# Keeping the first layer's result of 34 of 49 chunks in SBUF instead of DRAM

### What is the reference?

```python
    agg = agg / jnp.clip(tot, 1e-08, None)[:, None]
    x = h + agg
    ...
    return (x - mu) / jnp.sqrt(var + LN_EPS) * gamma + beta     # first layer

    x = x + first_layer(h, ...)                                  # result of the first layer, "x_mid"
    h = jnp.maximum(_layernorm(x, axis=-1), 0.0)
    msg = h2[src, rel_type] * norm                               # h2: two matmuls per relation on h
    agg = jax.ops.segment_sum(msg, dst, num_segments=100000)
    x = x + jax.nn.relu(agg + bias2)
```

### What was edited?

The buffers that only stage one uses are allocated in a scope of their own, which is left before a new tile `x_res` is allocated, so that it may lie over them. It holds the 16 node rows of each of the last 34 chunks, and four rows more. Chunks are laid out from the end to the start, 16 rows apart, and each writes 20 rows, its four edge rows first: chunk b + 1's last four node rows overwrite chunk b's edge rows, after these have been read into `x2b`. Chunks 0 to 14 still go through `x2`, the DRAM tensor and back.

The buffers of the last pass that lay in stage one's memory move to `kept_in`, `ygam` and `t2`. The loads of `x_mid` for the first four chunks are issued ahead of the wait for the additions.

```diff
+RES = 34
...
+        with ExitStack() as stage_one:
+            def sb1(name, shape, dt=F32):
+                return stage_one.enter_context(nc.sbuf_tensor(name, shape, dt))
...
+        x_res = sb("x_res", [P, RES * NR + TILES, H])
+
+        def x_rows(b):
+            if b < NBLOCK - RES:
+                return x2[b % 2][:, :, :]
+            at = (NBLOCK - 1 - b) * NR
+            return x_res[:, at:at + G, :]
...
-        x_last = [v[:, 0:PC] for v in (kept_out[0], kept_out[1], xt[0], xt[1])]
+        x_last = [v[:, 0:PC] for v in (kept_in[0], kept_in[1], kept_in[2], ygam[:, :, :].rearrange("p r h -> p (r h)"))]
...
-        out_sb = [v[:, :, :].rearrange("p r h -> p (r h)") for v in (rl[0], rl[1], sqd[0], sqd[1])]
+        out_sb = [t2[k // 2][:, :, :].rearrange("p r w -> p (r w)")[:, k % 2 * PC:(k % 2 + 1) * PC] for k in range(SLOTS)]
...
                 sp.wait_ge(S["x2_done"], b + 1)
-                sp.dma_start(x_mid[b], x2[b % 2][:, TILES:G, :].rearrange("p r w -> p (r w)")).then_inc(x_stored[b % 2], 16)
+                if b < NBLOCK - RES:
+                    sp.dma_start(x_mid[b], x2[b % 2][:, TILES:G, :].rearrange("p r w -> p (r w)")).then_inc(x_stored[b % 2], 16)
                 if b + T2S < NBLOCK:
                     load_chunk(b + T2S)
-            sp.wait_ge(x_stored[0], 16 * uses(NBLOCK - 1, 2))
-            sp.wait_ge(x_stored[1], 16 * uses(NBLOCK - 2, 2))
+            for p in range(2):
+                sp.wait_ge(x_stored[p], 16 * ((NBLOCK - RES - 1 - p) // 2 + 1))
+
+            def load_mid(b):
+                if b < NBLOCK - RES:
+                    sp.dma_start(x_last[b % SLOTS][:, :], x_mid[b]).then_inc(last_in[b % SLOTS], 16)
+
+            for b in range(SLOTS):
+                load_mid(b)
             sp.wait_ge(S["added1"], 16 * COLS)
             for b in range(NBLOCK):
                 s = b % SLOTS
                 need(sp, S["out_done"], b - SLOTS + 1)
                 sp.dma_start(agg_last[s][:, :], agg1_chunks[b]).then_inc(last_in[s], 16)
-                sp.dma_start(x_last[s][:, :], x_mid[b]).then_inc(last_in[s], 16)
+                if b >= SLOTS:
+                    load_mid(b)
...
-                    need(dve, x_stored[b % 2], 16 * (b // 2))
-                    V.tensor_tensor(x2[b % 2][:, :, :], ygam[:, :, :], on[:, :, 0:H], ALU.add).then_inc(S["x2_done"], 1)
+                    if b < NBLOCK - RES:
+                        need(dve, x_stored[b % 2], 16 * (b // 2))
+                    V.tensor_tensor(x_rows(b), ygam[:, :, :], on[:, :, 0:H], ALU.add).then_inc(S["x2_done"], 1)
                     dve.wait_ge(S["x2_done"], b + 1)
-                    V.tensor_tensor(x2b[:, :, :], x2[b % 2][:, 0:TILES, :], each(beta_b[:, :], TILES), ALU.add).then_inc(S["x2b_done"], 1)
+                    V.tensor_tensor(x2b[:, :, :], x_rows(b)[:, 0:TILES, :], each(beta_b[:, :], TILES), ALU.add).then_inc(S["x2b_done"], 1)
...
             for b in range(NBLOCK):
                 s = b % SLOTS
-                dve.wait_ge(last_in[s], 32 * uses(b, SLOTS))
-                V.tensor_tensor(x_beta[b % 2][:, :, :], x_last[s][:, :].rearrange("p (r h) -> p r h", r=NR), each(beta_b[:, :], NR),
+                stored = (NBLOCK - RES - 1 - s) // SLOTS + 1
+                dve.wait_ge(last_in[s], 16 * uses(b, SLOTS) + 16 * min(uses(b, SLOTS), stored))
+                mid = x_last[s][:, :].rearrange("p (r h) -> p r h", r=NR) if b < NBLOCK - RES else x_rows(b)[:, TILES:G, :]
+                V.tensor_tensor(x_beta[b % 2][:, :, :], mid, each(beta_b[:, :], NR),
                                 ALU.add).then_inc(S["x_beta_done"], 1)
```

More of the change, by code:

```diff
@@ L105, in build @@
         ident = sb("ident", [P, P])
-        centre = sb("centre", [2 * H, 2 * H])
-        iota_type = sb("iota_type", [P, NTYPE])
-        iota_hi = sb("iota_hi", [P, NHI])
         iota_rel = sb("iota_rel", [P, NREL])
-        iota_lo = sb("iota_lo", [P, 2])
         upto = sb("upto", [P, BE])
-        bias_rows = sb("bias_rows", [P, NR, H])
-        half_pi = sb("half_pi", [P, 1])
         eps = sb("eps", [P, 1])
[L115 to L121, removed]
         gamma_b = sb("gamma_b", [P, H])
@@ L126, in build @@
         rw2_sb = sb("rw2_sb", [P, KC, HALF])
[L127 to L130, removed]
         src_all = sb("src_all", [P, COLS], I32)
         dst_all = sb("dst_all", [P, COLS], I32)
-        key_all = sb("key_all", [P, COLS], I32)
-        turn0_all = sb("turn0_all", [P, COLS])
         turn1_all = sb("turn1_all", [P, COLS])
-        hi_int = sb("hi_int", [P, COLS], I32)
-        hi_all = sb("hi_all", [P, COLS])
@@ L138, in build @@
-        zs_all = sb("zs_all", [P, COLS])
         norm_all = sb("norm_all", [P, COLS])
         rel_all = sb("rel_all", [P, COLS], I32)
[L141 to L148, removed]
@@ L149, in build @@
-        rows = pair_of(sb, "rows", [P, BE], I32)
[L150 to L156, removed]
-        same = pair_of(sb, "same", [P, WIN])
-        low_hot = sb("low_hot", [P, 2, BE], BF16)
-        rl = pair_of(sb, "rl", [P, NR, H])
-        sqd = pair_of(sb, "sqd", [P, NR, H])
@@ L161, in build @@
[L161 to L183, removed]
+        rows = pair_of(sb, "rows", [P, BE], I32)
+        same = pair_of(sb, "same", [P, WIN])
@@ L185, in build @@
         t2 = ring_of(sb, T2S, "t2", [P, G, XW])
         kept_in = ring_of(sb, T2S, "kept_in", [P, TILES * H + KEPT])
-        junk_l = t2[0][:, :, :].rearrange("p r w -> p (r w)")
-        junk_q = t2[1][:, :, :].rearrange("p r w -> p (r w)")
         asum = sb("asum", [P, TILES])
@@ L208, in build @@
         ygam = sb("ygam", [P, G, H])
-        sums = [v[:, :, :].rearrange("p r h -> p (r h)")[:, k * TILES * AW:(k + 1) * TILES * AW].rearrange("p (t w) -> p t w", w=AW)
-                for v in (u, y, ysq, ynrm, ygam) for k in range(4)][0:LAG]
         x2 = pair_of(sb, "x2", [P, G, H])
@@ L228, in build @@
         sums1 = ring_of(sb, LAG1, "sums1", [P, TILES, H])
+        junk_l = t2[0][:, :, :].rearrange("p r w -> p (r w)")
+        junk_q = t2[1][:, :, :].rearrange("p r w -> p (r w)")
+        sums = [v[:, :, :].rearrange("p r h -> p (r h)")[:, k * TILES * AW:(k + 1) * TILES * AW].rearrange("p (t w) -> p t w", w=AW)
+                for v in (u, y, ysq, ynrm, ygam) for k in range(4)][0:LAG]
+        with ExitStack() as stage_one:
+            def sb1(name, shape, dt=F32):
+                return stage_one.enter_context(nc.sbuf_tensor(name, shape, dt))
+            centre = sb1("centre", [2 * H, 2 * H])
+            iota_type = sb1("iota_type", [P, NTYPE])
+            iota_hi = sb1("iota_hi", [P, NHI])
+            iota_lo = sb1("iota_lo", [P, 2])
+            bias_rows = sb1("bias_rows", [P, NR, H])
+            half_pi = sb1("half_pi", [P, 1])
+            w1t_sb = sb1("w1t_sb", [RAD, H])
+            b1_sb = sb1("b1_sb", [P, 1])
+            w2b_sb = sb1("w2b_sb", [P, H])
+            embt_sb = sb1("embt_sb", [GEMB, NTYPE])
+            adaptt_sb = sb1("adaptt_sb", [GEMB, GEMB])
+            ada = sb1("ada", [GEMB, NTYPE])
+            q_sb = sb1("q_sb", [NTYPE, NTYPE])
+            dist_sb = sb1("dist_sb", [P, COLS])
+            cw_a = sb1("cw_a", [P, COLS])
+            cw_b = sb1("cw_b", [P, COLS])
+            cw_all = sb1("cw_all", [P, COLS])
+            key_all = sb1("key_all", [P, COLS], I32)
+            turn0_all = sb1("turn0_all", [P, COLS])
+            hi_int = sb1("hi_int", [P, COLS], I32)
+            hi_all = sb1("hi_all", [P, COLS])
+            zs_all = sb1("zs_all", [P, COLS])
+            types_in = sb1("types_in", [P, 2 * NHI], I32)
+            types_lo = sb1("types_lo", [P, 2, NHI], BF16)
+            src_in = sb1("src_in", [NBLOCK, BE], I32)
+            low_int = sb1("low_int", [NBLOCK, BE], I32)
+            low_sb = sb1("low_sb", [NBLOCK, BE], BF16)
+            nodes = ring_of(sb1, AHEAD, "nodes", [P, TILES, TW])
+            once = ring_of(sb1, LAG, "once", [P, TILES], I32)
+            feat = pair_of(sb1, "feat", [RAD, BE])
+            lows = pair_of(sb1, "lows", [P, BE], BF16)
+            xt = pair_of(sb1, "xt", [P, NR // 2 * P])
+            xn = pair_of(sb1, "xn", [P, HR * H])
+            dsum = sb1("dsum", [P, HR])
+            dmean = sb1("dmean", [P, HR])
+            dc = sb1("dc", [P, HR, H])
+            low_hot = sb1("low_hot", [P, 2, BE], BF16)
+            rl = pair_of(sb1, "rl", [P, NR, H])
+            sqd = pair_of(sb1, "sqd", [P, NR, H])
+            kept_out = pair_of(sb1, "kept_out", [P, KEPT])
+            var = sb1("var", [P, G])
+            rsum = sb1("rsum", [P, NR])
+            rmean = sb1("rmean", [P, NR])
+            xsum = sb1("xsum", [P, TILES])
+            xmean = sb1("xmean", [P, TILES])
+            ec = sb1("ec", [P, TILES, H])
+            ecsq = sb1("ecsq", [P, TILES, H])
+            rstd = sb1("rstd", [P, TILES])
+            coef = sb1("coef", [P, TILES])
+            coef_r = sb1("coef_r", [P, TILES])
+            hdst = sb1("hdst", [P, TILES, H])
```

(11 more changed lines are left out.)

### Where does the old version spend its time?

The page is one execution under the profiler, slowest core; times in us unless marked ns, Lnnn a source line. Parts: engine busy times, 40 slices in busy tenths (PEclk is TensorE's granted clock), DMA queues, the critical chain, the costliest instruction groups (busy, mean ns, idle before and its releaser), DMA issues.

```text
span 1715.1 us, 20445 instructions
## 1 busy us (share of the span) xinstructions
PE 1120.0 (65%) x5094; PEld 814.0 (47%) x5094; DVE 1364.2 (80%) x4378; ACT 608.5 (35%) x1423; POOL 1060.7 (62%) x808
## 2 busy tenths in 40 slices
PE   2115888988999988883017888778777777782000
PEld 1003666666777666663005555555555555551000
DVE  4015999999999999993069999999999999992666
ACT  1002544444544454451014444444444444441000
POOL 7772322687866566556645878888888888863000
PEclk9999666666666566665555666666666666666555
DMA  6314999766666666652255656666666666645999
GB/s 177 99 38 146 316 313 322 208 143 164 146 146 151 139 146 137 144 136 38 11 183 160 162 153 154 158 169 156 168 159 155 153 155 163 164 77 152 415 414 375
DMA packets 165336, 298.62 MB, mean 174 GB/s; under 512 B 75034, under 2 KB 91627, under 8 KB 164324
## 3 DMA queue, kind: packets, MB, share of 16 engines
q1 hardware_dynamic: 89172, 253.42, 43.9%
q0 software_dynamic: 68992, 24.64, 16.6%
q10 hardware_dynamic: 7056, 19.27, 2.8%
HBM read 209.28 MB, written 127.50 MB: 196 GB/s over the span
## 4 chain that ended last, share of the span: by engine, by line
POOL 23%; DMA 18%; issue 16%; DVE 15%; PE 14%; ACT 1%; SPq 0%; POOLq 0%; ACTq 0%; DVEq 0%
POOL agg L452 14%; DMA kept_out<-x_mid 7%; PE ps_s L542 6%; POOL agg L490 3%; POOL nodes L411 3%; PE ps_k L616 3%; DMA agg<-y,once 2%; PE ps_m L629 2%; POOL t L480 2%; DVE same L817 2%; DMA agg<-u,once 2%; DMA agg<-ynrm,once 2%; DMA agg<-ysq,once 2%; DVE ynrm L1030 2%; DVE x L1035 2%
## 5 line engine op out<-in xcount | busy, mean ns | idle before, releaser
L490 POOL DMA_INDIRECT agg<-sums,once x196 | 331.0, 1689 | 77.7 <-issue 57.5
L542 PEld LDWEIGHTS ps_s<-msg,same 128*128 128x128 f32 x1856 | 362.0, 300 | 34.1 <-issue 31.8
L542 PE MATMUL ps_s<-msg,same 128*128 128x48 f32 (+1 forms) x1856 | 366.7, 379 | 3.2 <-DVE msg L925 2.2
L411 POOL DMA_INDIRECT nodes<-in_table,dst_all x196 | 195.9, 999 | 159.7 <-DVE hdst L914 100.4
L480 POOL DMA_INDIRECT t<-agg,src_all x196 | 215.5, 1100 | 84.1 <-issue 57.0
L616 PE MATMUL ps_k<-h_t,rw_sb 56*128 56x256 f32 x588 | 124.9, 540 | 134.2 <-issue 97.0
L528 PE MATMUL ps_k<-types_lo,low_hot 128*128 128x392 bf16 x196 | 94.4, 481 | 115.8 <-issue 57.2
L616 PEld LDWEIGHTS ps_k<-h_t,rw_sb 56*128 56x128 f32 x588 | 66.0, 258 | 174.2 <-issue 112.6
L629 PE MATMUL ps_m<-hid,rw_sb 128*64 128x256 f32 x588 | 135.9, 632 | 0.0
L797 DVE SCALAR_TENSOR_TENSOR t<-iota_hi,hi_all,ps_k 128x392 f32<-128x392 f32 x196 | 114.0, 618 | 17.9 <-issue 11.0
L452 POOL DMA_INDIRECT agg<-u,once x48 | 76.6, 1595 | 62.7 <-DMA agg<-in_both 21.9
(11 more groups left out here) (155 smaller groups left out, 2626.1 us busy)
## 6 DMA issues: line engine op xcount, KB each, us to landing
agg<-in_both SPq DMA_DIRECT2D x14, 2758.0 KB
t<-agg SPq DMA_DIRECT2D x49, 784.0 KB
kept<-kept_out SPq DMA_DIRECT2D x49, 404.0 KB
kept_in<-kept SPq DMA_DIRECT2D x49, 404.0 KB
agg<-bias_rows SPq DMA_DIRECT2D x49, 384.0 KB
x_mid<-x SPq DMA_DIRECT2D x49, 384.0 KB
rows<-in_src_rows SPq DMA_DIRECT2D x49, 256.0 KB
rows<-in_dst_rows SPq DMA_DIRECT2D x49, 256.0 KB
```

The costliest lines, as they stand in the source:

```text
L411: pool.indirect_dma_start(nodes[s][:, t, :], None, table, bass.IndirectOffsetOnAxis(ap=dst_all[:, c:c + 1], axis=0)).then_inc(nodes_in[b % ...
L490: pool.indirect_dma_start(agg1, bass.IndirectOffsetOnAxis(ap=once1[b % LAG1][:, t:t + 1], axis=0), sums1[b % LAG1][:, t, :], None, compute ...
L542: last = mm(ps_s[:, t * width:(t + 1) * width], kept_same[:, at:at + P], m[:, v, :], start=(v == t), stop=(v == a + w - 1))
```

### How fast was the old version?

| | before |
|---|---|
| median of 3 runs | 1717.35 us (1715.68 to 1723.86) |
| the profiled execution | 1717.13 us, span 1715.1 us |
| VectorE (DVE) busy | 1364.2 us, 80% of the span |
| TensorE (PE) busy | 1120.0 us, 65% |
| GpSimd (POOL) busy | 1060.7 us, 62% |
| ScalarE (ACT) busy | 608.5 us, 35% |
| DMA | 298.62 MB, mean 174 GB/s |
| HBM | 209.28 MB read, 127.50 MB written |

### What happened to the run time?

The edit saved 1.7% of the run time.

The changed kernel took 1690.01 us (median of 4 runs, 1687.4 to 1690.33) against 1717.89 us for the kernel before beside it (4 runs, 1715.68 to 1723.86): a ratio of 0.983, 95% interval 0.980 to 0.986. That is 27.9 us or 1.7% less; 1681 us was forecast, in a range of 1673 to 1694 us.

The account below looks back on a forecast made before the run. The prediction took the last pass as bound by transfers, with VectorE close to the limit after the change. About 35 us less there and 1 us in the pass before made 1717 less 36, 1681 us, range 1673 to 1694 us.

Parts of the forecast that it names:

- The last pass: Last pass: 147 pieces of 384 KB at 0.99 us fall to 109, 108 us; with 3 us more, about 111 us.
- VectorE as the next limit: Last pass: VectorE's 1.96 us per chunk nears two pieces' 1.99 us; 0.1 us more for each of 34 chunks, 3 us.
- The loads ahead: Before the last pass: four x_mid loads move ahead of the wait for additions, where DMA engines are 0.25 busy.
- The second pass: Pass before the last: 34 stores of 384 KB go away; not bound by transfers, gain 0 to 4 us, counted 1.
- The strongest way to the other side: Both passes: the large resident tile slows VectorE, 1 us longer per chunk of the 34 in each, ending near 1750 us.
- a fixed start: Whole kernel: the sum took 36 us off 1717 us, with no term for a change in stage one's time.

### Why the forecast held for the last pass and was 9 us low in all

**The main cause.** The kernel is faster because its last pass, bound by transfers, moves 34 loads of 384 KB less. With the old placement of buffers and these 34 stores and loads simply left out (and the first four remaining loads of `x_mid` issued ahead), the kernel took 1691.1 us against 1726.2 us, 35.1 us less, and its last pass 110.5 us. With the resident tile it took 111.5 us instead of 146.4. With the new placement of buffers alone, and all data through DRAM, nothing changed: 1724.0 against 1726.2 us, ratio 0.999 with an interval of 0.997 to 1.001.

**The last pass, right in kind, and its number partly by luck.** The step was: 147 pieces of 384 KB in 146 us are 0.99 us each, 109 remain, 108 us, and 3 us more since VectorE comes close to its limit; 111 us. Measured: 111.5 and 110.7 us in two profiles. The pass is bound by the transfers and shrinks with them, as forecast. But two errors cancel. The 0.99 us spread the pass's start and end, which don't shrink, over all pieces; in the middle of the pass a piece took 0.96 us (2.87 us for three, over the last 28 chunks of the kernel before). So the 34 resident chunks, forecast at 2.1 us each, took 65.9 us in the first profile and not 71, while the start and the end made up for it: the first 15 chunks took 42.9 us instead of 41, and 2.7 us passed from the last operation to the end, for which the sum had no term.

The rate fell only a little: 414 GB/s in the 71 us from 1617 us on before, 390 GB/s in the same 71 us after, with the DMA share at 1.03 and 1.01. The Trainium skill, page "DMA: Bandwidth & Descriptors", section "Where 436 GB/s comes from", puts the ceiling of the 16 SBUF ports at 435 GB/s, and one core's share of its HBM at about 358 GB/s, a stack's 716 GB/s over two cores, of which it says that it binds for transfers between HBM and SBUF. With one core running, the trace goes above that second figure: 414 GB/s of loads and stores together.

**VectorE as the next limit, right in kind, too large in size.** The step took 1.96 us for a chunk's two operations and counted 0.1 us more for each resident chunk than for its two pieces. Two operations back to back take 1.87 us, and the chunks ran at 1.92 us, which is twice the 0.96 us of a piece, so next to nothing was added. The two limits are as close as the step said: VectorE waited only 0.4 us in the last 28 chunks together, and with one of the two operations left out the period was still 1.89 us, the pass 109.3 us, and VectorE idled 0.93 us at each chunk until a store had landed. VectorE's share of the pass is 2 us at most.

**The loads ahead, a gain without its cost.** The forecast took four pieces at 0.99 us off the pass, 4 us, and put them at nothing in the stretch that they move to, since the DMA engines are 0.25 busy there. With these loads put back behind the wait the pass took 113.7 us instead of 111.5 and 110.7: 2 to 3 us, in one profile. And they had a cost: they run beside GpSimd's last additions, each group of which waits for the one ahead to land. One such wait was 4.8 and 5.1 us in the changed kernel and 2.9 us with the loads put back, and the last 16 additions took 37.5 to 37.9 us in four profiles with the loads ahead and 35.1 to 35.5 us in four without. The 2.3 us lost there about cancel what the last pass gains.

**The second pass, no gain.** 1 us was counted for 34 stores less (0 to 4). From the first addition of the second layer to the start of the last pass it took 648.3 to 650.8 us in three profiles with these stores and 650.4 to 653.6 us in five without, four of which hold the 2.3 us of the loads ahead. Its DMA share fell from 0.62 to 0.58, and its time did not: as the forecast said, transfers don't bound it.

**The strongest way to the other side didn't come.** VectorE works on the large tile at 0.96 us, as on the small buffers.

**The step that failed: a fixed start.** The sum subtracted 36 us from a median of 1717 us as if all that lies ahead of the last pass repeated. It doesn't. In the first pair of profiles the last pass was 34.9 us shorter and began 8.4 us later, which leaves the 26.5 us between the spans; in a second pair, on another chip, it was 35.0 us shorter and began 5.6 us later. In the first pair the lateness is there at the last addition of stage one (865.7 against 857.2 us). Eight profiles have that addition anywhere between 852.8 and 866.9 us: the changed kernel at 865.7 and 857.0, the kernel before at 852.8 and 857.2, its placement of buffers with the 34 stores and loads left out at 863.3, the new placement with all of them at 866.3. The last two ran on a chip where the kernel before took 1726.2 us, 8 us more than in the first session, and the new placement alone 1724.0 us, so there the new placement costs nothing. On the other chips both pairs show the changed kernel later, by 8.5 and 4.3 us at that addition, and a cost of a few microseconds is not ruled out.

The variation builds up in GpSimd's chain of additions, where each group of four waits for the one ahead to land: mostly 2.3 us with nothing else under way, up to 5.95 us beside other transfers. All waits of this chain above 4 us stand beside bulk transfers. The Trainium skill, page "DMA: Bandwidth & Descriptors", section "Issuing engines are not separate DMA queues", says that transfers started by different engines run on the same 16 DMA engines and interleave; the trace fits that, with these 2.3 and 5.95 us. Why one run meets them worse than another was not found.

With the changed kernel and the kernel before repeated on one chip the difference was 29.9 us, while the kernel before, run twice as two kernels, differed from itself by 5.8 us (1721.0 and 1715.2 us). Whether the change is worth 28 or 35 us in all therefore stays open; 35 us of it are seen in the last pass itself. The measured 1690 us lies inside the range of 1673 to 1694 us, but no term of the range was a start that wanders, so that it held is partly luck. The chance of 0.95 for faster, with 0.03 for the same, was too sure: the forecast gain was 2.1%, the measured one 1.7%, and against a line of 2% that is the same time.

### What carries over to other kernels?

Where a pass is bound by transfers, the bytes taken out of it can be counted at the rate that the pass shows, provided the next engine has room. Take the rate from the middle of the pass (here 0.96 us for a piece), and count its start and end apart, since they don't shrink. Check the next engine's gapless time for a unit of work (here 1.87 us) against the transfers' (1.92 us), since past that point fewer bytes bring little. Here the stores taken out of a pass with a DMA share of 0.62 brought nothing that the profiles show. Loads moved into a stretch where the DMA engines look idle are not free if a chain of small transfers is the critical path there: here they cost it 2.3 us. And before a few microseconds are blamed on a change, compare how far the same milestone wanders in repeated runs of both kernels.

### What did the runs show of the hardware that was not expected?

- One and the same program, run as two kernels on one chip in the same session, had medians of 1715.23 us (15 runs) and 1721.04 us (10 runs), a difference of 5.8 us that its interval (1.001 to 1.005) does not cover. A difference of 0.3% between two kernels like this one can therefore come from something other than their code. On another chip it had 1726.23 us (13 runs).
- The landing of four indirect additions of GpSimd took mostly 2.3 us beyond the last issue when nothing else was under way (DMA share 0.25) and up to 5.95 us beside bulk transfers (DMA share 0.62).
- Four loads of 384 KB issued beside these additions, at the end of the second pass, lengthened the last 16 additions from 35.3 to 37.6 us on average (four profiles each), although the stretch behind them had a DMA share of 0.25 before.
- Allocating the SBUF buffers in another order changed neither the total (1724.0 against 1726.2 us, ratio 0.999) nor the 0.96 us of a VectorE operation of the last pass.
